# Loads in three groups, ones rows written by VectorE, and set-up products among the score units

## The diff under test

SyncE's loads are cut into three groups: 14 go ahead of the stacks of batch 0; the 8 of the field follow the first six stacks of batch 1, and the 10 of the spectral and output weights follow its other four. GpSimd makes the low parts of batch 1 and issues their stacks ahead of the loads of x for batches 2 to 7. The ones rows of KA are written by two VectorE memsets, in place of DMAs. The product We2 with h1, the product of Wout and Win_v and the small products with bout leave the part before step -1 and go into its units 0 to 2. The field's selection product uses four row groups of TensorE. The eight pieces of the spectral products go into units 4 to 14 of step 0's first phase (batch 2's projection moves to units 0 to 3), with the sums of x and the rotation rows on VectorE; the rest goes among the 12 units of the second phase. The diff, cut to its core (ScalarE's and VectorE's orders are adapted to it):

```diff
-LOADS = ("cols", "bc2", "csT", "wc1c", "wqk", "we1", "be1", "wc1x", "wc2", "wv", "bv", "ident", "woutn", "win_qk",
-         "we2", "ln", "win_v", "bout", "binqk", "binv", "pe", "sel",
-         "wr", "wi", "dcos", "dsin", "quat", "id2", "wo", "bor", "woT", "obias")
+FIRST_LOADS = ("cols", "wqk", "bc2", "csT", "wc1c", "wc1x", "wc2", "wv", "bv", "we1", "be1", "ident", "woutn", "win_qk")
+FIELD_LOADS = ("we2", "ln", "win_v", "bout", "binqk", "binv", "pe", "sel")
+LATE_LOADS = ("wr", "wi", "dcos", "dsin", "quat", "id2", "wo", "bor", "woT", "obias")
...
+            load(FIRST_LOADS)
             stack("A", 0, (0, 1))
-            one_rows("A")
+            stack("A", 1, (0,))
+            load(FIELD_LOADS)
+            stack("A", 1, (1,))
+            load(LATE_LOADS)
...
-                if there(s + 2):
+                if s >= 0 and there(s + 2):
                     stack("A", s + 2, (0,))
                 if there(s + 1):
                     shift("A", s + 1)
-                if there(s + 2):
+                if s >= 0 and there(s + 2):
...
+            for i in range(2):
+                dve.memset(A["K"][i][SHIFT:KDIM, :, :], 1.0).then_inc(k_ones["A"], 1)
...
+            remainders("A", 1)
+            lows("A", 1)
+            stack_low("A", 1)
...
-                if 10 < k < 15:
-                    dve.wait_ge(mm_set, 10 + k - 11)
-                    dve.tensor_copy(FA[:, 2 * (k - 11):2 * (k - 11) + 2, :], FIELD_BANKS[k - 11][:]).then_inc(cp_set, 1)
+                    for g in range(4):
+                        c = dve.tensor_scalar(fldr[32 * g:32 * g + NB, :], fld[:], fst[:, 7:8], FIELD, ALU.mult, ALU.mult)
+                    c.then_inc(cp_set, 1)
+                if k > 13:
+                    for n in (0, 3) if k == 14 else (1, 2):
+                        dve.wait_ge(mm_set, 10 + n)
+                        dve.tensor_copy(FA[:, 2 * n:2 * n + 2, :], FIELD_BANKS[n][:]).then_inc(cp_set, 1)
...
+            def sum_x(n):
+
+                for b in (2 * n, 2 * n + 1):
+                    dve.wait_ge(x_in[b], 16)
+                dve.tensor_reduce(xsum[:, 2 * n:2 * n + 2, :], x[:, 2 * n:2 * n + 2], AX.X, ALU.add).then_inc(x_sum, 1)
+
+            def spectral_out(n):
+
+                dve.wait_ge(mm_set, 14 + n)
+                dve.tensor_copy((UT, NT)[n][:], side[n][:]).then_inc(cp_set, 1)
+
+            def store_sum_v():
...
-                if s == -1:
-                    store_max("A", 0)
-                    rotations()
-                    for b in range(NB):
-                        dve.wait_ge(x_in[b], 16)
-                    dve.tensor_reduce(xsum[:], x[:], AX.X, ALU.add).then_inc(x_sum, 1)
-                    rotation_rows()
-                    for n, to in enumerate((UT, NT)):
-                        dve.wait_ge(mm_set, 14 + n)
-                        dve.tensor_copy(to[:], score[n][:]).then_inc(cp_set, 1)
-                    dve.wait_ge(vs_mm, 1)
-                    dve.wait_ge(vconsts, 6)
-                    for k in range(KT):
-                        c = dve.tensor_scalar(vsum[:, k, :], side[0][:, k * NB:(k + 1) * NB], bv_sum[:, k:k + 1], None, ALU.add)
-                    c.then_inc(vs_sb, 1)
-                    continue
+                    if s == 0:
+                        if k == 1:
+                            rotations()
+                        if k in (3, 5, 12, 14):
+                            sum_x((3, 5, 12, 14).index(k))
+                        if k in (6, 8):
+                            rotation_rows((6, 8).index(k))
+                        if k == 10:
+                            spectral_out(0)
+                        if k == 15:
+                            spectral_out(1)
                 for k in range(SCORE_B):
                     if there(s - 1):
                         if k < 4:
                             maxima("B", s - 1, k, slice(4 * k, 4 * k + 4), P, 0)
                         else:
...
+                if k == 0:
+                    loaded("bout", "win_v")
+                    pe.wait_ge(cp_set, 1)
+                    for m in range(2 * KT):
+                        product(scoreT[1][:, E + m:E + m + 1], [(w["win_qk"][:, n, cut(m)], w["bout"][:, n:n + 1]) for n in range(KT)])
+                    for m in range(KT):
+                        at = E + 2 * KT + m
+                        mm = product(scoreT[1][:, at:at + 1], [(w["win_v"][:, n, cut(m)], w["bout"][:, n:n + 1]) for n in range(KT)])
+                    mm.then_inc(mm_set, 1)
+                    loaded("we2")
+                    pe.wait_ge(act_set, 3)
+                    product(scoreT[1][0:NB, 0:E], [(h1T[:, n, :], w["we2"][:, n, :]) for n in range(KT)]).then_inc(mm_set, 1)
+                if k in (1, 2):
+                    m = k - 1
+                    mm = product(scoreT[0][:, m * E:(m + 1) * E], [(w["woutn"][:, n, cut(m)], w["win_v"][:, n, :]) for n in range(KT)])
+                    if k == 2:
+                        mm.then_inc(mm_set, 1)
+                if k == 7:
...
                     for i in range(2):
-                        mm = pe.matmul(FIELD_BANKS[k - 10][:, i * S:(i + 1) * S], w["sel"][:, 2 * (k - 10) + i, :], fld2[:],
-                                       start=True, stop=True)
-                    mm.then_inc(mm_set, 1)
-
-            def spectral():
-
-                loaded("wr", "wi", "dcos", "dsin")
-                for n in range(2):
+                        for g in range(4):
+                            mm = pe.matmul(FIELD_BANKS[g][:, i * S:(i + 1) * S], w["sel"][32 * g:32 * g + NB, i, :],
+                                           fldr[32 * g:32 * g + NB, :], start=True, stop=True)
+                            if i == 1:
+                                mm.then_inc(mm_set, 1)
+
+            def spectral(n, piece):
+
+                if piece == 0:
+                    loaded(*(("wr", "wi", "dcos", "dsin") if n == 0 else ()))
+                    pe.wait_ge(qk_f["A"], 5 + n)
                     if n == 1:
                         pe.wait_ge(cp_set, 12)
-                    terms = (((w["wr"], "dcos"), (w["wi"], "dsin")), ((w["wr"], "dsin"), (wi_neg, "dcos")))[n]
-                    for m in range(KT):
-                        mm = product(score[n][:, m * E:(m + 1) * E], [(a[:, k, cut(m)], w[f][:, k, :]) for a, f in terms for k in range(KT)])
+                m, half_of = piece // 2, piece % 2
+                a, f = (((w["wr"], "dcos"), (w["wi"], "dsin")), ((w["wr"], "dsin"), (wi_neg, "dcos")))[n][half_of]
+                for k in range(KT):
+                    mm = pe.matmul(side[n][:, m * E:(m + 1) * E], a[:, k, cut(m)], w[f][:, k, :], start=half_of == 0 and k == 0,
+                                   stop=half_of == 1 and k == KT - 1)
+                if piece == 3:
                     mm.then_inc(mm_set, 1)
 
             def sum_v():
 
-                pe.wait_ge(x_sum, 1)
-                pe.wait_ge(z_exp, 1)
+                pe.wait_ge(x_sum, 4)
+                pe.wait_ge(cp_set, 14)
...
+                    if s == 0:
+                        if k < 4:
+                            project_a(2, k // 2, k % 2)
+                        if k in (4, 6, 7, 8):
+                            spectral(0, (4, 6, 7, 8).index(k))
+                        if k in (10, 11, 12, 14):
+                            spectral(1, (10, 11, 12, 14).index(k))
...
+                    if k == 1 and s == 0:
+                        sum_v()
+                        effective()
                     if k == 1 and there(s + 1):
...
+                    if s == 0:
+                        if k == 4:
+                            rotated()
+                        if k in (6, 9, 11):
+                            output_weights((6, 9, 11).index(k))
...
-                if s == -1:
-                    spectral()
-                    sum_v()
-                if s == 0:
-                    output_weights()
```

More of the change, by code:

```diff
@@ L235, in _, with load @@
         def _(sp):
-            for name in LOADS:
-                sp.dma_start(w[name][:], d[name]).then_inc(ld[name], 16)
+            def load(names):
+                for name in names:
+                    sp.dma_start(w[name][:], d[name]).then_inc(ld[name], 16)
             def stack(n, b, which):
@@ L368, in _ @@
             pool.tensor_tensor(fst[:, 4:5], fst[:, 3:4], half[0:NB, :], ALU.pow).then_inc(pool_set, 1)
-            remainders("A", 1)
-            lows("A", 1)
             for s in STEPS:
+                if s == 0:
+                    pool.wait_ge(dve_set, 13)
+                    pool.tensor_tensor(qn[:, 2:3], qn[:, 0:1], half[:], ALU.pow).then_inc(pool_set, 1)
+                    pool.tensor_tensor(qn[:, 3:4], qn[:, 1:2], half[:], ALU.pow).then_inc(pool_set, 1)
                 if there(s - 1):
@@ L484, in _ @@
                                bias=w["be1"][:, k:k + 1]).then_inc(act_set, 1)
+            for c in range(2):
+                split_mid("A", 1, c)
             act.wait_ge(cp_set, 1)
```

(171 more changed lines are left out.)

80 lines of the change are left out of this document (23 added, 57 removed).

## The computation

```python
attn = softmax(q @ k.T / sqrt(HD))                      # A: no mask
coh  = sigmoid(tanh(comb @ Wc1.T + bc1) @ Wc2.T + bc2)
mod  = attn * coh;  mod = mod / (mod.sum(-1) + 1e-08)
fp   = layernorm(relu(c @ We1.T + be1) @ We2.T + be2) * ln_g + ln_b
fa   = softmax(fp @ pe.T)
mod  = (1 - 0.21) * mod + 0.21 * fa
a    = (mod @ v) @ Wout.T + bout
x    = x + causal_attention(a)                          # B: 16 heads, in_proj, out_proj
x    = x + real(ifft(fft(rotate(x_filtered)) @ w_freq)) + bias
```

## Where the time went without the edit

| | before |
|---|---|
| time, median of 3 | 455.98 us (455.18 to 457.17) |
| profiled execution: time / span | 456.31 us / 454.6 us |
| busy PE / DVE / ACT / POOL | 382.3 / 290.3 / 220.4 / 168.4 us |
| mean granted clock of TensorE | 0.926 |
| SyncE's queue issues loads / stacks of batch 0 | 0.8 to 16.9 us / 16.9 to 23.1 us |
| last set-up product before step -1 starts / ends | 32.36 us / 33.4 us |
| first score unit of batch 0 / transpose of its maxima | 40.03 us / 61.93 us |
| first score unit of step 0 | 72.3 us |
| row of maxima (QA<-shiftA), issue to landing | 1.9 us |
| first score unit of step 1 | 111.4 us |

### Its profile

One profiled execution on the slowest core, in us unless ns is written; L12 is line 12 of the kernel. 1 busy time (PEld: TensorE's weight loads), 2 busy tenths in 40 slices (PEclk: granted clock), 3 DMA queues, 4 the chain that ended last, 5 costly groups with the idle time before them and its releaser, 6 DMA issues.

```text
span 454.6 us, 7781 instructions
## 1 busy us (share of the span) xinstructions
PE 382.3 (84%) x2930; PEld 261.6 (58%) x2930; DVE 290.3 (64%) x593; ACT 220.4 (48%) x446; POOL 168.4 (37%) x259
## 2 busy tenths in 40 slices
PE   3893989898997998999899899989898988567762
PEld 3661457585664656677666667765565545344441
DVE  2046578663587569688877968787796466537140
ACT  1610004722842774875577477658456754234330
POOL 1742000511431452736264454527044342614330
PEclk9995559999998999999999999999999998959786
DMA  7998022190985969486594949467510910940100
GB/s 217 294 215 130 9 40 21 29 112 3 136 104 56 115 81 121 63 92 110 78 112 53 161 54 115 74 118 88 65 50 22 130 50 1 115 71 3 48 0 23
DMA packets 33788, 38.39 MB, mean 84 GB/s; under 512 B 7240, under 2 KB 29256, under 8 KB 33752
## 3 DMA queue, kind: packets, MB, share of 16 engines
q1 hardware_dynamic: 30296, 27.42, 43.6%
q0 software_dynamic: 3456, 10.49, 12.2%
HBM read 9.25 MB, written 2.10 MB: 25 GB/s over the span
## 4 chain that ended last, share of the span: by engine, by line
PE 55%; DVE 17%; SPq 8%; DMA 7%; issue 5%; ACT 5%; POOL 1%; ACTq 0%; DVEq 0%
PE side L868 12%; PE weighed L1065 8%; PE score L997 5%; PE scoreT L1027 5%; PE side L979 5%; PE side L857 4%; DVE nmaxB L679 4%; SPq L247 4%; DMA QA<-partA 4%; DMA QB<-partB 3%; SPq L237 3%; PE scoreT L1045 3%; PE score L857 3%; PE score L1013 3%; DVE invA L724 3%
## 5 line engine op out<-in xcount | busy, mean ns | idle before, releaser
L437 ACT ACTIVATE prob<-scoreT 128x512 f32<-128x512 f32 x224 | 131.0, 600 | 151.1 <-PE scoreT L1045 81.6
L679 DVE TENSOR_REDUCE nmaxA<-score 128x2 f32<-128x512 f32 x128 | 85.5, 684 | 48.8 <-PE score L997 47.8
L679 DVE TENSOR_REDUCE nmaxB<-score 128x2 f32<-128x512 f32 (+1 forms) x96 | 65.2, 683 | 33.2 <-PE score L1013 32.3
L315 POOL TENSOR_SCALAR_AFFINE_SELECT prob<-prob 128x256 f32<-128x256 f32 (+1 forms) x96 | 45.7, 485 | 83.3 <-ACT prob L437 81.9
L997 PE MATMUL score<-KA,QA 96*128 96x256 bf16 x256 | 52.0, 289 | 10.4 <-DMA QA<-partA 6.6
L1027 PE MATMUL scoreT<-QA,KA 98*128 98x256 bf16 x256 | 48.9, 274 | 4.3 <-ACT prob L437 3.6
L1045 PE MATMUL scoreT<-QB,KB 98*128 98x256 bf16 (+1 forms) x256 | 38.8, 257 | 11.3 <-DMA QB<-partB 8.8
L868 PE MATMUL side<-oA,w2qk 128*128 128x256 f32 x128 | 36.3, 411 | 10.7 <-DVE oA L754 10.5
L324 POOL TENSOR_TENSOR rA<-fA,partA 128x512 f32<-128x512 f32 x16 | 18.5, 1156 | 57.6 <-ACT partA L423 57.6
L1013 PE MATMUL score<-KB,QB 96*128 96x128 bf16 (+1 forms) x256 | 38.4, 253 | 0.0
L1027 PEld LDWEIGHTS scoreT<-QA,KA 98*128 98x128 bf16 x256 | 21.7, 98 | 29.0 <-issue 10.5
(11 more groups left out here) (174 smaller groups left out, 609.9 us busy)
## 6 DMA issues: line engine op xcount, KB each, us to landing
KA<-partA SPq DMA_DIRECT2D x40, 128.0 KB, 6.8
QA<-partA SPq DMA_DIRECT2D x40, 128.0 KB, 7.0
KB<-partB SPq DMA_DIRECT2D x40, 128.0 KB, 5.3
QB<-partB SPq DMA_DIRECT2D x40, 128.0 KB, 5.6
x<-xT_in POOLq DMA_DIRECT2D x8, 256.0 KB, 11.2
xres<-xo_in POOLq DMA_DIRECT2D x8, 256.0 KB, 7.2
y_out_dram<-ybuf POOLq DMA_DIRECT2D x8, 256.0 KB, 5.1
QA<-partA POOLq DMA_DIRECT2D x8, 128.0 KB, 4.8
```

The costliest lines, as they stand in the source:

```text
L315: pool.affine_select(out=block, in_=block, compare_op=ALU.is_ge, fill=0.0, base=0, pattern=[[0, 2 if i < 4 else 4], [1, P]], channel_multi ...
L437: act.activation(prob[unit % 2][:, at:at + 2 * S], scoreT[k % 2][:], ACT.Exp, scale=SCALE).then_inc(t_exp[n], 1)
L679: dve.tensor_reduce(to, score[k % 2][:].rearrange("p (h s) -> p h s", s=cols), AX.X, ALU.max, negate=True).then_inc(s_max[n], 1)
```

## Timing with the edit

Slower: a run takes 2.7% more time than it did.

The changed kernel takes 467.06 us (median of 4, 466.20 to 469.11) beside 455.58 us for the kernel before on the same chip: ratio 1.0274, 95% interval 1.0242 to 1.0306. It is slower by 2.7%, outside the range of the prediction and on the other side. The profiled execution has a span of 465.5 us (before: 454.6) at a mean granted clock of 0.910 (before: 0.926).

What follows compares the result with a forecast made beforehand. The prediction took the start, within the first 111 us, to be bound by DMA. Its terms (-7, -2, -10, +4, +8, -2) sum to -9 us; it took 446.0 us, range 436.0 to 457.0.

Steps and rivals of the forecast that it cites:

- step -1 gets going near 33 us: Start of step -1: batch 0's stacks land near 30 us, unit 0's field loads follow; 33 us in place of 40, -7.
- Step -1 takes about 20 us, -2: Length of step -1: maxima, the field's chain and moved products share it; about 20 us in place of 22, -2.
- The spectral products leave the gap, -10, and the row of maxima shows, +4: Gap before step 0: spectral products and sums leave, -10; the maxima's row on its way to QA is uncovered, +4.
- The spectral pieces come back in step 0's first phase at full clock, +8: Step 0's first phase: spectral pieces take 8.4 us at full clock, VectorE stays about level with TensorE; +8.
- The second phase hides waits, -2: Step 0's second phase: the output weights placed there hide some waits, -2.
- The other side: Start through step 0: late field loads idle TensorE, half clock, VectorE's work delays step 0; 460 us; slower given 0.12.
- the premise: Start of the kernel: DMA-bound, TensorE has nothing to do until batch 0's stacks land, 16.88 us after the last was issued.

## Looking back

### Why the prediction was wrong

**The main cause.** The change puts the eight loads of the field into SyncE's queue behind the 16 stacks of batches 0 and 1, and puts the products that need them into the first score unit. TensorE then waits 14.2 us for bout, a load of 1 KB that was 18.75 us under way. With these loads issued ahead of the stacks and nothing else altered, the kernel took 450.87 us (ratio 0.9884, 0.9814 to 0.9954, to the kernel before) in place of 467.06 (1.0274, 1.0242 to 1.0306): that one position is worth 16 us, more than the whole loss, and with it mended the change is a gain of 1.2%. The other way round, the new order of loads and stacks, put into the kernel before, made it 475.17 us (1.0435, 1.0374 to 1.0495). The new placement with all loads ahead of the stacks was within 0.8% of before (457.25 us, 1.003, 0.9983 to 1.0077).

The placement isn't free either: of the 11.0 us that step 1 starts later, 3.9 are the late first unit and 7.1 arise behind it. From the first score unit after the wait to step 1 the changed kernel took these 7.1 us more than the one before; with the field's loads ahead of the stacks it was 5.2 us more, and with all loads ahead 6.8. Only an earlier landing of the stacks pays for that. Part of it is that the moved products used to be made before 33.4 us, while TensorE waited for batch 0's stacks anyway; now they come after the stacks. No run has the field's loads ahead of the stacks together with the old placement, so whether the placement is worth keeping stays open.

**The step that failed: "step -1 gets going near 33 us".** It was 43.9, so a term of -7 became +3.9. The stacks of batch 0 did land as early as predicted (forecast 30, measured 29.3), and the prediction named the wait that followed, but priced it at 3 us; it was 14.2. The traffic ahead was mis-sized: 16 stacks by SyncE and 4 by GpSimd, 2.6 MB, drained from 13.2 to 37.5 us, 1.2 us each, near 110 GB/s with all DMA engines busy, a third of the 359 GB/s at which loads of weights and of x moved right after. Then bout shared the engines with GpSimd's loads of x: with these held back until bout was there, it was 14.3 us under way in place of 18.75 (462.08 us, ratio 1.0159). With the field's loads behind 10 stacks in place of 16, it was 9.7 us under way, came 12.5 us earlier, and the kernel took 453.91 us (0.9956). The Trainium skill, page "DMA: Bandwidth & Descriptors", section "Queues, rings and completion order", states that on each DMA engine the descriptors of a ring are consumed in order, and that an engine takes turns between the queue rows that have work. Both runs agree with it: fewer transfers ahead in its own queue took 9.0 us off bout's way, and less traffic on the other queue 4.4 us. The two don't add up, since with six stacks fewer ahead bout also came before most of the other queue's bytes.

**"Step -1 takes about 20 us, -2": wrong, +5.4.** Its units took 27.3 us after bout (before: 21.9). VectorE was busy for only 16.4 of them. The prediction let the maxima, the field's chain and the moved products share the stage, but the engines worked in turn: first TensorE made 7.1 us of moved products without a break while VectorE stood still, then TensorE waited for the maxima. Part of it is the half clock: with 39 extra matmuls through the wait the granted clock stayed at 1.00 until 48 us, past the products with bout, and the stage shrank from 27.3 to 24.0 us (44.8 to 68.8), still 2.1 above before; the whole time hardly moved (466.02 us, 1.0234, 1.0157 to 1.0310). Without the wait for bout the stage took 25.6 us.

**"The spectral products leave the gap, -10, and the row of maxima shows, +4": right.** The gap before step 0 went from 10.4 to 4.4 us, 1.9 of which are the transfer to QA.

**"The spectral pieces come back in step 0's first phase at full clock, +8": right in size, +7.6, and in part by luck.** TensorE was busy for 24.95 of 25.5 us (before: 15.91 of 17.9), so VectorE's added work didn't pace it. The price isn't all spectral: the eight pieces, about 0.87 us apart, make 7.0 us in place of the 8.4 in the sum, and 1.4 us of that went into time in which TensorE had been idle. But the first three units ran mostly at the lower clock (75.6 to 82.3 us; the phase has a mean of 0.89), where the sum had full clock; at the 1.3 us of the unit behind them they would have taken 2.8 us less, by my estimate. Removing 6.0 us ahead of step 0 and adding 7.6 in it, this move gains nothing.

**"The second phase hides waits, -2": wrong, +0.1.** It took 21.3 us (before: 21.2); TensorE was busy for 20.1 of them in place of 18.95, so the interleaving left no time free.

**The other side, as named.** The prediction's strongest counter-case was this one (late field loads, TensorE idle in unit 0, half clock into step 0, and VectorE's work delaying it: 460 us). All of it came about but the last, and the time was 7 us above even its figure. The stacks' rate could be read before: in the kernel before, SyncE's queue moved 0.64 of the 0.67 MB between 40 and 46 us, stacks of batch 1, at 112 GB/s with the engines mostly full, or 1.2 us for 128 KB. Eight more stacks behind a landing at 30 us (six by SyncE, two by GpSimd) give, as an estimate, near 40 us and not 33. I used a guess for their drain in place of count times duration.

**The sum and the premise.** The terms add up to -9, which is 447 from 455.98; the forecast took 446. And TensorE did have work for most of the 16.88 us in which it was said to have nothing to do: it was idle for only the last 6.6 of them.

### What to carry to other kernels

Before a small load is put behind a batch of transfers in a queue, count the transfers ahead and multiply by the time that one takes when the engines are full (here 1.2 us for a stack of 128 KB), and compare with the moment at which the in-order engine needs it; a free slot earlier in the queue (SyncE stood idle from 8.0 to 13.2 us here) cost nothing: with the field's loads in it the stacks landed at 28.6 us in place of 29.3. When loads are sorted by urgency, sort them by the new order of their users: this change moved the users forward into unit 0 and the loads backward. Before products are moved out of the set-up, look whether TensorE waits there anyway; work done in a wait is free where it is. And the length of a stage in which two engines take turns is not the longer of their busy times: here 27.3 us with 21.6 and 16.4 busy.

### What the runs showed of the hardware

A full DMA engine isn't a fast one: in the changed kernel the engines were as busy at 118 GB/s (stacks) as at 355 (loads of weights and of x), and the switch took one slice of 0.45 us.

Four row groups ran the field's selection products side by side. The groups view, before and after, both at half clock: each matmul record still takes 670 ns, but the sum of both groups went from 8.2 to 4.2 us of busy time, and in the timeline all 16 records lie within 2.1 us (67.14 to 69.2) in place of four stretches of 2.0 us:

```profile
L1132 PE MATMUL weighed<-fld,w_sel 8*128 8x256 f32 x8 | 4.1, 670 | 0.0
L1132 PE MATMUL scoreT<-fld,w_sel 8*128 8x256 f32 x8 | 4.1, 670 | 0.0
```

```profile
L1176 PE MATMUL scoreT<-fldr,w_sel 8*128 8x256 f32 x8 | 2.1, 670 | 0.0
L1176 PE MATMUL weighed<-fldr,w_sel 8*128 8x256 f32 x8 | 2.1, 670 | 0.0
```

The Trainium skill, page "TensorEngine Tiling (Array Packing)", section "Key Properties", states that different tiles can execute LdWeights and Matmul in parallel. The trace agrees: 8.0 us became 2.1.

Extra matmuls held the granted clock at 1.00 through a 14 us wait, but it was down to 0.63 at 48 to 49 us and to 0.50 right after, with TensorE busy for the whole of these stretches. In the kernel before it stayed at 0.50 from 50 to 60 us, with TensorE busy for 10.00 of 10 us.
